# Attention mask moved from TensorE products to a GpSimd multiply, with maxima in fours, more exponential buffers and new instruction orders

## The diff under test

The second layer's scores are no longer masked on TensorE. GpSimd multiplies each exponential of the second layer with the adjacency in place (`cut1`), and the weighing waits for that. `edge_tiles`, its building and its loads are gone. Of its 16 KB per partition, `exp_b` gets two more slots, and the first layer gets a buffer of its own for its exponentials and its row (`exp_p`). The maxima are made four heads at a time. VectorE waits for its outstanding reductions of the setup in one place more (`dots_done`). All four order strings are new (one is shown).

```diff
-AT_ONCE = {"mx": 2, "st": 4}
+AT_ONCE = {"mx": 4, "st": 4}
...
-    "tensor": ("b2 t m t m b4 m p m b2 t b5 m b2 m a b m2 b a m a b a m b2 s a m b m3 b a2 m a m a m s a t s m s p "
-           "a s m s m b s m2 b m b3 s2 m b a b2 s m a2 m a m b m a m b m b m a m2 a2 b m a2 b m a m a b m2 a p "
-           "a3 m a b p m b m2 p b2 m a4 m a b p a b m a m a p m p a2"),
+    "tensor": ("t2 m2 b t b m b5 m2 p b2 m4 b3 m b m s b m b m s m b2 s b2 m s b p b a4 b m s m b m2 p a3 b a2 b a "
+           "b m b3 s b a m2 b a2 m b a3 m4 b2 a6 m b p a2 m2 a2 m t m3 a2 m b2 m2 p b m3 a b a3 m a m p a b p "
+           "b a2 p b a2 m"),
...
-        edge_tiles = sb("edge_tiles", [P, HG, T, N], BF16)
...
+        exp_p = sb("exp_p", [P, T + 1, N])
...
-        SLOTS = T + 2
+        SLOTS = T + 4
...
-            return exp_a[:, j, :] if idx == 0 else exp_b[:, ((idx - 1) * T + j) % SLOTS, :]
+            return exp_p[:, j, :] if idx == 0 else exp_b[:, ((idx - 1) * T + j) % SLOTS, :]
...
-            return exp_a[:, T, :] if idx == 0 else below_b[:]
+            return exp_p[:, T, :] if idx == 0 else below_b[:]
...
+            def cut1(b, g, t, hh):
+                pool.wait_ge(*after(b, moved(("st", g, t, hh))))
+                pool.tensor_tensor(exp1(g, t, hh).bitcast(I32), exp1(g, t, hh).bitcast(I32), edge_t[:, t, :], ALU.mult)\
+                    .then_inc(sig.raised("probs1", (g, t, hh)), 1)
+
...
+                for g in range(G1):
+                    for t in range(T):
+                        for p in parts["st"]:
+                            yield "st", g, t, p
+                            for hh in heads_of("st", p):
+                                cut1(b, g, t, hh)
...
-                        pe.matmul(bank(key)[:], first_row_r[at, :], max_rows[at, g, :], start=False, stop=False)
-                    for c in range(HG):
-                        for hh in heads:
-                            at, keys, key = slice(hh * D1, (hh + 1) * D1), slice(c * D1, (c + 1) * D1), ("st", g, t, hh)
-                            last = pe.matmul(bank(key)[keys, :], ident_b[at, at], edge_tiles[at, c, t, :], start=False, stop=True)
-                            if c == HG - 1:
-                                last.then_inc(filled(key), 1)
+                        pe.matmul(bank(key)[:], first_row_r[at, :], max_rows[at, g, :], start=False, stop=True)\
+                          .then_inc(filled(key), 1)
...
-                        pe.wait_ge(*after(b, moved(("st", g, t, hh))))
+                        pe.wait_ge(*after(b, sig.value("probs1", (g, t, hh))))
```

More of the change, by code:

```diff
@@ L189, in gat_mix_program @@
         ident_in, first_row = o_t[:, 0, 0:P], o_t[:, 1, 0:P]
-        edge_bias_t = xb[:].rearrange("p t f -> p (t f)").bitcast(BF16).rearrange("p (t n) -> p t n", n=N)
         given = {"wq": h_sb[:, 0:2, :], "wk": h_sb[:, 2:4, :], "wv": below_b[:].rearrange("p (k n) -> p k n", n=F),
@@ L379, in gat_mix_program @@
         xt_loaded = new_semaphore("xt_loaded")
-        edge_tiled = new_semaphore("edge_tiled")
         stored = new_semaphore("stored")
@@ L388, in gat_mix_program @@
         READY = 12
-        CONSTANTS = ["w0", "ident_r", "ident_b", "edge_bias", "edge_bias_t", "first_row_r", "bo", "wq", "wk", "wv", "w2", "adj_t_r", "degree", "wo3", "wh", "wa"]
+        CONSTANTS = ["w0", "ident_r", "ident_b", "edge_bias", "first_row_r", "bo", "wq", "wk", "wv", "w2", "adj_t_r", "degree", "wo3", "wh", "wa"]
         n_loads = {s: 0 for s in loaded}
@@ L444, in _ @@
                 load_row("back", n, src)
-            sp.wait_ge(constants, made("edge_bias_t"))
-            for hh in range(HG):
-                for c in range(HG):
-                    sp.dma_start(edge_tiles[hh * D1:(hh + 1) * D1, c], edge_bias_t[c * D1:(c + 1) * D1])\
-                      .then_inc(edge_tiled, 16)
             def begin(i):
@@ L768, in mid_stream @@
                 yield "mr", 0
-                if b == 0:
-                    pe.wait_ge(edge_tiled, 16 * HG * HG)
                 max_to_rows(b, 0)
@@ L902, in below_out @@
                 if idx == 0:
-                    needed = [product_of(("sum", G1 - 1), -1), sig.value("with_b2", 1, -1)]
+                    needed = [moved(("top", 0), -1)]
                 else:
@@ L941, in exps1 @@
                         key, at = ("st", g, t, hh), g * T + t - 2
-                        for count in highest(b, product_of(key), *([] if hh else [sig.value("weighed", (at // T,
-                                             at % T)) if at >= 0 and at % T < T - 1 else product_of(("sum", at // T)) if at >= 0 else product_of("a01")])):
+                        if at >= 0:
+                            read = [sig.value("weighed", (at // T, at % T)) if at % T < T - 1 else product_of(("sum", at // T))]
+                        else:
+                            read = [product_of(("sum", G1 - 1), -1), sig.value("with_b2", 1, -1)]
+                        for count in highest(b, product_of(key), *([] if hh else read)):
                             act.wait_ge(*count)
@@ L1025, in settled, with dots_done @@
                 dve.sem_inc(waits_taken, 1)
-            taken, parted = [], []
+            taken, parted, waited = [], [], [0]
+            def dots_done():
+                if len(taken) > waited[0]:
+                    dve.wait_ge(dots, len(taken))
+                    waited[0] = len(taken)
             def dot(dst, m, a):
@@ L1054, in constants_pre @@
                 dve.tensor_scalar(edge_bias[:], adj_i, -NO_EDGE, NO_EDGE, ALU.mult, ALU.add).then_inc(constants, 1)
-                dve.tensor_scalar(edge_bias_t, edge_t[:], -NO_EDGE, NO_EDGE, ALU.mult, ALU.add).then_inc(constants, 1)
                 dve.tensor_copy(first_row_r[:], first_row).then_inc(constants, 1)
@@ L1146, in mask_rows @@
                     if t == 0:
+                        dots_done()
                         dve.wait_ge(*after(b, product_of(key)))
@@ L1170, in summed @@
                     dve.wait_ge(*after(b, product_of(("a3", held // T, T - 1))))
+                elif idx == 0 and j == 0:
+                    for count in earlier(b, product_of("a01", -1)):
+                        dve.wait_ge(*count)
                 dve.scalar_tensor_tensor(high_exp(idx, j), below_row(idx), f_and_g(idx)[3][:, j:j + 1], bank(("top", idx))[:],
```

## The computation

```python
# L0: additive attention (one head), output joined with h
e = leaky_relu(att_self + att_neigh.T, 0.2) + NEG * (1 - adj)
out = concat(softmax(e) @ h, h)
# L1: eight-head dot-product attention, head size 32
scores = where(adj == 0, -inf, q @ k.T / sqrt(32))
out = softmax(scores) @ v, heads joined, @ Wo.T + bo
# L2: messages
out = deg * (x @ Wi.T + b) + adj @ (x @ Wj.T)
# L3: four additive-attention heads, elu, one more such head over
#     their 1024 features, elu, a feed-forward block, a layer norm
# after each layer: x = layernorm(x + layer(x, adj))
```

## The kernel as it stood

| | |
|---|---|
| time, median of 3 | 2781.2 us (2779.53 to 2783.17) |
| profiled execution, its own time | 2779.69 us |
| its span in the profile | 2777.9 us |
| TensorE busy (PE) | 2465.8 us, 89% |
| VectorE busy (DVE) | 2018.4 us, 73% |
| ScalarE busy (ACT) | 1068.8 us, 38% |
| GpSimd busy (POOL) | 768.0 us, 28% |
| chain that ended last | PE 62%, DVE 20%, issue 6%, POOL 6%, ACT 2% |

### One profiled run, no edit

One profiled execution on the slowest core, in us unless ns is written; L12 is line 12 of the kernel. 1 busy time (PEld: TensorE's weight loads), 2 busy tenths in 40 slices (PEclk: granted clock), 3 DMA queues, 4 the chain that ended last, 5 costly groups with the idle time before them and its releaser, 6 DMA issues.

```text
span 2777.9 us, 48989 instructions
## 1 busy us (share of the span) xinstructions
PE 2465.8 (89%) x18308; PEld 1852.9 (67%) x18308; DVE 2018.4 (73%) x5474; ACT 1068.8 (38%) x2017; POOL 768.0 (28%) x640
## 2 busy tenths in 40 slices
PE   5789899898989989899898989989898998989876
PEld 3376767667676766767677676766767677666764
DVE  4776776868778687776868777686877868777563
ACT  1234343343524334353443524334352433434331
POOL 1031413224132231413223132332413223141231
PEclk9789999999999999999999999999999999999988
DMA  6000000000000000000000000000000000000000
GB/s 176 9 8 9 8 17 8 16 2 16 9 8 16 8 9 9 16 9 9 16 1 16 9 8 17 8 9 9 16 9 8 16 1 16 2 16 2 1 9 8
DMA packets 30632, 38.92 MB, mean 14 GB/s; under 512 B 2624, under 2 KB 24000, under 8 KB 30400
## 3 DMA queue, kind: packets, MB, share of 16 engines
q1 hardware_dynamic: 30400, 35.79, 4.2%
HBM read 25.30 MB, written 8.39 MB: 12 GB/s over the span
## 4 chain that ended last, share of the span: by engine, by line
PE 62%; DVE 20%; issue 6%; POOL 6%; ACT 2%; DVEq 0%; POOLq 0%
PE bank L658 19%; PE bank L854 8%; PE bank L602 8%; PE bank L745 4%; PE bank L751 4%; PE bank L726 3%; PE bank L596 3%; POOL exp_b L519 3%; PE bank L676 3%; DVE picked L1153 2%; DVE h_sb L1124 2%; PE bank L628 2%; PE bank L789 2%; DVE exp_b L1171 2%; DVE xb L1124 2%
## 5 line engine op out<-in xcount | busy, mean ns | idle before, releaser
L519 POOL TENSOR_TENSOR exp_b<-exp_b,edge_t 128x512 int32<-128x512 int32 x320 | 404.7, 1290 | 1137.1 <-ACT exp_b L911 1137.1
L658 PE MATMUL bank<-vals_b,exp_b 128*128 128x257 f32 x2560 | 618.5, 390 | 17.6 <-POOL exp_b L519 17.5
L658 PEld LDWEIGHTS bank<-vals_b,exp_b 128*128 128x128 f32 x2560 | 474.0, 192 | 126.5 <-issue 35.7
L1184 DVE CUSTOM_DVE_ANT_0 bank<-bank,edge_bias 128x512 f32<-128x512 f32 x512 | 340.8, 719 | 63.5 <-PE bank L676 63.5
L1001 ACT ACTIVATE h_sb<-bank,rden_g_b 128x256 f32<-128x256 f32 x320 | 151.6, 474 | 527.9 <-DVE rden_g_b L1347 525.9
L945 ACT ACTIVATE exp_a<-bank 128x512 f32<-128x512 f32 x512 | 264.3, 603 | 179.5 <-PE bank L734 179.5
L911 ACT ACTIVATE exp_b<-exp_b,vals_b 128x512 f32<-128x512 f32 x320 | 218.2, 727 | 131.3 <-DVE exp_b L1171 131.3
L1153 DVE CUSTOM_DVE_ANT_0 picked<-bank,edge_bias 128x512 bf16<-128x512 f32 x384 | 242.0, 686 | 15.2 <-PE bank L628 11.1
L854 PE MATMUL bank<-wo_sb,ht_all 128*128 128x260 f32 x1024 | 230.7, 384 | 10.1 <-ACT ht_all L892 10.1
L1171 DVE SCALAR_TENSOR_TENSOR exp_b<-below_b,vals_b,bank 128x512 f32<-128x512 f32 x320 | 221.5, 742 | 16.8 <-PE bank L628 16.8
L1339 DVE TENSOR_SCALAR h_sb<-h_sb 128x256 f32<-128x256 f32 x320 | 99.7, 312 | 173.1 <-ACT h_sb L1001 173.1
(11 more groups left out here) (174 smaller groups left out, 4557.6 us busy)
## 6 DMA issues: line engine op xcount, KB each, us to landing
x_t<-in_x_t SPq DMA_DIRECT2D x16, 512.0 KB, 3.7
xa<-in_x SPq DMA_DIRECT2D x16, 512.0 KB, 3.9
out<-h_sb SPq DMA_DIRECT2D x16, 512.0 KB, 2.9
edge_tiles<-xb SPq DMA_DIRECT2D x16, 128.0 KB, 5.7
exp_b<-in_adj SPq DMA_DIRECT2D x1, 1024.0 KB, 7.9
edge_t<-in_adj_t SPq DMA_DIRECT2D x1, 1024.0 KB, 10.1
wo_sb<-in_L_gnn_W_out SPq DMA_DIRECT2D x1, 1024.0 KB, 8.0
ht_all<-in_L_gnn_W_heads SPq DMA_DIRECT2D x8, 128.0 KB, 4.9
```

The costliest lines, as they stand in the source:

```text
L519: pool.tensor_tensor(high_exp(idx, j).bitcast(I32), high_exp(idx, j).bitcast(I32), edge_t[:, j, :], ALU.mult)\
L658: last = pe.matmul(bank(key)[:, i * width:(i + 1) * width], high_exp(idx, c)[:, t * P:(t + 1) * P], vals[:, c, 0:width], start=c == 0, sto ...
L1184: dve.tensor_tensor_reduce(bank(key)[:], bank(key)[:], edge_bias[:, t, :], 1.0, START_MAX, ALU.add, ALU.max, max_c[:, g, t, hh:hh + 1]).th ...
```

## Timing with the edit

The edit cost 8.3% of the run time.

| | before | after |
|---|---|---|
| time, median | 2780.4 us | 3012.1 us (3009.35 to 3013.93) |
| ratio | | 1.083, 95% interval 1.081 to 1.085 |
| profiled execution, its own time and span | 2779.7, 2777.9 us | 3012.0, 3010.2 us |
| TensorE busy, idle in the span | 2465.8, 312.1 us | 2567.6, 442.6 us |
| VectorE, GpSimd busy | 2018.4, 768.0 us | 2197.4, 1404.0 us |

The account below looks back on a forecast made before the run. The prediction took TensorE to bound the kernel: 2781 us, less 46 for mask products, 35 for maxima in fours and 15 for orders and buffers, plus 10 for waits, gives 2695 us, between 2640 and 2765.

Parts of the forecast that it names:

- What comes off TensorE mostly comes off the time: TensorE, busy 2465.8 of 2777.9 us, bounds the kernel; removing sixteen mask products per score tile gains 46 us.
- Maxima in fours give 35 us: Score-tile maxima on TensorE: four take 0.59 us against 0.86 for two pairs, a gain of 35 us.
- The new orders bring 15 us: Additive-attention heads: eight exponential slots, first-layer buffers and new orders shorten two TensorE waits on VectorE, 163 us, by 15.
- Four multiplies between exponentials and use cost 10 us: Second layer: 5.2 us of GpSimd multiplies before each tile's use, and groups of four banks, add 10 us of waits.
- GpSimd has the time: GpSimd: 512 added multiplies, 660 us, make it about 1430 us busy, half the time, so not the bound.
- The strongest other side: Score stretch: GpSimd late, TensorE waits another 1 us in 128 tiles, orders bring nothing, 2828 us; chance of slower 0.12.

## Looking back

### Why the prediction was wrong

The prediction said 2695 us, the kernel takes 3012.1 us. There are two main causes, and each alone makes the kernel slower than before. The new orders: with maxima in pairs and without the multiplies, the same products take 2741.0 us in the orders of before and 2945.2 us in the new ones, 204 us more. The multiplies: in the orders of before, with pairs, the kernel takes 2984.5 us with them, 243 us more. Both together, with the fours, cost 271 us and not 447: in the new orders the multiplies add only 67 us, and with the multiplies the new orders and the fours add only 28. So no share of the loss belongs to one of them alone. Step by step:

- **"What comes off TensorE mostly comes off the time": held.** With the mask products taken off and everything else as before (but for the buffers) the kernel took 2741.0 us, a gain of 40 us where 46 were forecast from the mask products' 0.36 us per tile.
- **"Maxima in fours give 35 us": right on the products, wrong on the time.** In the orders of before the fours made the products 27 us shorter, yet the kernel 40 us slower (2781.1 us), because TensorE's idle time grew by 57 us. In the new orders fours and pairs take the same 2945.2 us. The estimate priced the products and not the waits around them. Whether the four banks that VectorE has to empty, one in about 0.66 us, made those waits, or the later place of each tile's first two maxima in that run, is not shown.
- **"The new orders bring 15 us": the first step that failed.** It looked at two waits only, 162.7 us, and both together did fall, to 90.5 us in the changed kernel. But an order decides about every wait. In the new one VectorE works off the statistics and norms of other streams while TensorE waits for the parts of its next product (50.2 us before the head products, 2.0 us in the kernel before), and maxima stand in a row instead of between large products. The sequence costs 204 us: 73 us of idle time, and 131 us because the same products run longer. Time spent at the lower clock grew: with mean granted clocks of 0.944 and 0.900 and levels of 0.5 and 1 (1.2 and 2.4 GHz), it is about 0.112 x 2740 = 307 us in the old sequence and 0.200 x 2944 = 589 us in the new one. Laid over each other, the traces' clock and product records have TensorE busy at the lower level for 231 and 516 us. In the changed kernel products of one kind, 272 columns wide, follow each other every 0.23 us at the lower level and every 0.125 us at the higher one; by that, 285 us more at the lower level cost an estimated 285 x (1 - 0.125 / 0.23) = 130 us, which is the whole of the 131. The prediction had no term for the clock.
- **"Four multiplies between exponentials and use cost 10 us": the second step that failed, mis-sized.** They cost 67 us in the new orders and 243 us in the old ones (2741.0 to 2984.5 us). GpSimd has the time, as forecast: 1404.0 us busy of 3010.2. But it delivers a head every 1.29 us, and the four heads' weighing products, which share TensorE's strips side by side when they start together, then start one behind the other: in the old orders the weighing went from 138.4 to 265.0 us busy with 47.9 us of waits, and TensorE waited 43 us more for VectorE's maxima. In the changed kernel, in the new orders, the weighing is busy 170.5 us (165 without the multiplies) and waits 4.5 us: these orders hide almost all of it, which is their better half. What the 67 us consist of there is not shown; TensorE idles 58 us more than without the multiplies (442.6 against 384.4).
- **The strongest other side** (2828 us, by GpSimd running late) named the right direction and a smaller part of the reason: it charged 128 us for the waits on GpSimd, and it let the orders bring nothing at worst, not lose 204 us.
- **Slower VectorE operations while GpSimd works**, the most visible difference between the two pages (VectorE busy +179 us, the elu subtraction 604 ns instead of 312), are not what costs the 165 us that stay when the multiplies are left out. With as many multiplies on data that nobody waits for, the kernel took 2925.6 us, 20 us less than without them, although TensorE idled 43 us more; its products were 60 us shorter at a higher clock. Those multiplies were lighter (1050 ns against 1291), so a smaller cost by this way is not excluded.

What stays open: which part of the new sequence costs most. The four strings wait on each other and were changed together; they weren't split by engine. Of the 131 us of longer products, the part of the lower clock is an estimate from the granted clock; no run held the clock still. Why the clock was higher with the multiplies aside is open too. And in the old orders the multiplies' place in GpSimd's order was taken from ScalarE's; no run tried another place.

### What to carry to other kernels

A new order of the work is a change of its own, and it can be larger than the change that it comes with: price it by all of TensorE's idle time and by the time at the lower clock, and measure the old order with the new work and the new order with the old work before they are put together. An engine that has room can still be too slow as a link: what counts is how far apart it delivers to products that ran side by side. Products made shorter by taking more banks at once have to be charged for the waits that come with it, here 57 us of idle time against 27 us saved. And where two changes each cost something, run each without the other: here 204 and 243 us made 271.

### What the runs showed of the hardware

- In the stretch of the changed kernel shown above, the granted clock went from 1.00 to 0.50 in a wait of 5.2 us, and the products behind it ran at 0.50 for another 3.7 us before the clock was back at 1.00. What the clock costs can't be read off TensorE's idle time alone: the run with multiplies aside idled 43 us more than the run without them and had the higher clock, 0.929 against 0.898.
- VectorE operations between SBUF tiles grow long while GpSimd multiplies, small ones by the largest factor: the addition of two 128x4 tiles went from a mean of 170 to 542 ns, and one 128x256 subtraction took up to 1423 ns with a median of 295. The 183 of its 320 instances that no multiply overlapped took at most 297 ns, the 137 others 1017 ns in the mean. The Trainium skill ("SBUF — State Buffer", section "Who interferes with whom") says that a VectorE operation with two SBUF inputs contends with a GpSimd instruction that reads SBUF, that a tensor_scalar can enter a two-port mode that contends too, and that the one that starts second is blocked until the other's whole instruction is through. The trace agrees: the longest subtraction is 1130 ns over the shortest, 293 ns, which is within one GpSimd multiply of 1290 ns. In which mode the subtraction ran no row shows.
- Products in four strips of TensorE ran side by side when all were ready and one head after the other when they came late: the weighing of four heads took 1.07 us together, and 1.2 us for each head when the multiplies fed them. The Trainium skill ("TensorE: Matmul & The Clock Gate", section "Part 3: Packing small matmuls — row/col tiling") says that products in different tiles of the array run at the same time and that they start in strict order; the first agrees with the 1.07 us, and by the second one late head would hold up those behind it, which no run here shows by itself.
